# Halving the vector instructions that form the low part of the expert weights, and moving four sums forward

### What is the reference?

```
xn = layernorm(x)                                   # (1024, 256)
q, k, v = xn @ Wq + bq, xn @ Wk + bk, xn @ Wv + bv  # retention, chunk by chunk, with a running state
scores = softmax(xn @ gate_w.T)                     # 64 experts, the best 6 of each token, shares renormalised
gu  = xn @ w_gate_up[e].T                           # per expert: 2 x 176 columns, gate and up
act = silu(gu[:, :176]) * gu[:, 176:] * share
routed = sum over the six experts of act @ w_down[e].T
shared = silu(xn @ sg.T) * (xn @ su.T) @ ws_down.T
out = x + retention + routed + shared
```

### What was edited?

`w_low` becomes two instructions, one for each half of the columns (which are the two halves of the contraction). In `expert_dve` the first half of tile t+2 stays at the head; the second stands behind `scol` and ahead of `gcol`. `wlo_sb` counts halves, and PE waits for each half ahead of the one matmul that uses it. `bias_kv` becomes 16 instructions of half the size, one in every third tile from tile 16 on instead of eight in every fourth, and the two waits on `kvb_ready` count to 16. In `LAST_SUMS` the sums of all four pairs move forward by one place, `finish` of pairs 0 and 1 with them; `finish` of pair 2 keeps its place.

```
-            def w_low(t, k):
-                dve.wait_ge(whi_sb, t + 1)
-                if not (isinstance(t, int) and t < 2):
-                    dve.wait_ge(gu_ps, t - 1)
-                V.tensor_tensor(rr(w_lo[:, k % 2, :]), w1_sb[:, k % RING, 0:4 * F], w_hi[:, k % 4, :],
+            def w_low(t, k, h):
+                if h == 0:
+                    dve.wait_ge(whi_sb, t + 1)
+                    if not (isinstance(t, int) and t < 2):
+                        dve.wait_ge(gu_ps, t - 1)
+                cols = slice(h * 2 * F, (h + 1) * 2 * F)
+                V.tensor_tensor(rr(w_lo[:, k % 2, cols]), w1_sb[:, k % RING, cols], w_hi[:, k % 4, cols],
                                 ALU.subtract).then_inc(wlo_sb, 1)
...
-            def bias_kv(c):
-                part = kv[:, c, :] if isinstance(c, int) else kv[:, bass.ds(c, 1), :].rearrange("p a h -> p (a h)")
-                V.tensor_tensor(part, part, bkv_sb[:], ALU.add).then_inc(kvb_ready, 1)
+            def bias_kv(n):
+                cols = slice((n % 2) * H, (n % 2 + 1) * H)
+                part = kv[:, n // 2, cols]
+                V.tensor_tensor(part, part, bkv_sb[:, cols], ALU.add).then_inc(kvb_ready, 1)
...
                 if ahead:
-                    w_low(t + 2, t + 2)
+                    w_low(t + 2, t + 2, 0)
...
                 V.scalar_tensor_tensor(scol[:, t:t + 1], place, -1.0, pad[:, t:t + 1], ALU.add, ALU.add)\
                     .then_inc(scol_ready, 1)
+                if ahead:
+                    w_low(t + 2, t + 2, 1)
...
-            PIECES_FROM, BIAS_FROM, BIAS_EVERY = 6, 16, 4
+            PIECES_FROM, BIAS_FROM, BIAS_EVERY = 6, 16, 3
...
-            LAST_SUMS = [[], [], [], [(sum_parts, 0)], [(finish, 0), (sum_parts, 1)], [(finish, 1), (sum_parts, 2)],
-                         [(finish, 2), (sum_parts, 3)], [(finish_one, 6)]]
+            LAST_SUMS = [[], [], [(sum_parts, 0)], [(finish, 0), (sum_parts, 1)], [(finish, 1), (sum_parts, 2)],
+                         [(sum_parts, 3)], [(finish, 2)], [(finish_one, 6)]]
...
-                for n, (a, b, ready) in enumerate(((xT, w_hi, None), (xT_lo, w_hi, xlo_sb), (xT, w_lo, wlo_sb))):
+                for n, (a, b, ready) in enumerate(((xT, w_hi, None), (xT_lo, w_hi, xlo_sb), (xT, w_lo, None))):
                     if ready is not None:
                         pe.wait_ge(ready, t + 1)
                     for h in range(NG):
+                        if n == 2:
+                            pe.wait_ge(wlo_sb, t * NG + (h + 1))
```

More of the change, by code:

```diff
@@ L630, in _ @@
             act_e.wait_ge(y_ps, n_ov + TILES)
-            act_e.wait_ge(kvb_ready, NC)
+            act_e.wait_ge(kvb_ready, 2 * NC)
             act_e.wait_ge(shared_in, 96)
@@ L883, in extra_indices @@
                 link(indices(lst, pad[:, E + n:E + n + 1], gidx[:, E + n:E + n + 1]))
-            def bias_kv(c):
-                part = kv[:, c, :] if isinstance(c, int) else kv[:, bass.ds(c, 1), :].rearrange("p a h -> p (a h)")
-                V.tensor_tensor(part, part, bkv_sb[:], ALU.add).then_inc(kvb_ready, 1)
+            def bias_kv(n):
+                cols = slice((n % 2) * H, (n % 2 + 1) * H)
+                part = kv[:, n // 2, cols]
+                V.tensor_tensor(part, part, bkv_sb[:, cols], ALU.add).then_inc(kvb_ready, 1)
             pieces = (extra_expert, extra_base, extra_select, extra_place, extra_hot, extra_hot_rest)
-            w_low(0, 0)
+            for h in range(NG):
+                w_low(0, 0, h)
             dve.wait_ge(kv_ps, NC)
@@ L894, in _ @@
             dve.wait_ge(zero_ready, 3)
-            w_low(1, 1)
+            for h in range(NG):
+                w_low(1, 1, h)
             gate_up(0, 0, rows[:, 0, H:H + 1])
@@ L934, in _ @@
                     pieces[t - PIECES_FROM](0, link)
-                if t >= BIAS_FROM and (t - BIAS_FROM) % BIAS_EVERY == 0 and (t - BIAS_FROM) // BIAS_EVERY < NC:
+                if t >= BIAS_FROM and (t - BIAS_FROM) % BIAS_EVERY == 0 and (t - BIAS_FROM) // BIAS_EVERY < 2 * NC:
                     bias_kv((t - BIAS_FROM) // BIAS_EVERY)
@@ L962, in ov_body @@
                 extra_weight(0, 0, olink)
-                w_low(j + TILES, 0)
+                for h in range(NG):
+                    w_low(j + TILES, 0, h)
                 x_low(j + TILES, 0)
@@ L1272, in _ @@
                     if m == 3:
-                        pe.wait_ge(kvb_ready, NC)
+                        pe.wait_ge(kvb_ready, 2 * NC)
                         pe.wait_ge(y_sb, n_ov + TILES)
```

### Where does the old version spend its time?

How to read it: one execution, slowest core, us unless ns; L and a number is a source line. 1 busy time by engine, 2 the same in 40 slices (tenths; PEclk the granted TensorE clock), 3 DMA queues, 4 the chain that set the end, 5 groups by cost and what they waited for, 6 DMA issues and landing times.

```text
span 267.2 us, 5950 instructions
## 1 busy us (share of the span) xinstructions
PE 248.3 (93%) x1602; PEld 211.9 (79%) x1602; DVE 190.3 (71%) x513; ACT 166.3 (62%) x469; POOL 173.1 (65%) x149
## 2 busy tenths in 40 slices
PE   8797778699999999999999899989989999999994
PEld 6563556599889999999999789979875455899994
DVE  3949956677997887888788577677752744645996
ACT  1278716588778888888888778778843564522411
POOL 5185855856777878787878777878777787700000
PEclk9999999999999999999999999999999999999997
DMA  6998931899888799889889879889944421159922
GB/s 198 311 381 274 316 99 51 274 323 278 291 298 243 236 295 297 308 264 284 265 265 296 289 259 281 291 257 304 347 166 129 170 76 71 65 182 412 373 71 79
DMA packets 27131, 64.59 MB, mean 242 GB/s; under 512 B 5940, under 2 KB 13340, under 8 KB 26592
## 3 DMA queue, kind: packets, MB, share of 16 engines
q1 hardware_dynamic: 19440, 47.88, 54.6%
q0 software_dynamic: 7664, 16.41, 18.5%
HBM read 58.53 MB, written 11.01 MB: 260 GB/s over the span
## 4 chain that ended last, share of the span: by engine, by line
PE 60%; DVE 16%; DMA 11%; issue 5%; ACT 3%; POOL 3%; SPq 0%; DVEq 0%; POOLq 0%; ACTq 0%
PE ps L1189 16%; DMA long_slab<-table,gcol 9%; PE ps L1217 8%; PE ps L1218 8%; PE ps L1287 8%; PE ps L1175 4%; PE ps L1199 4%; PE ps L1343 2%; DVE one_hots L765 2%; PE ps L1313 2%; POOL long_slab L466 2%; DVE sgu_slab L1000 2%; DMA x_slab<-in_x 2%; PE ps L1298 1%; DVE one_hots L776 1%
## 5 line engine op out<-in xcount | busy, mean ns | idle before, releaser
L466 POOL DMA_INDIRECT long_slab<-table,gcol x65 | 75.5, 1162 | 25.6 <-issue 15.4
L1189 PE MATMUL ps<-w_split,xT_both 128*128 128x352 f32 x390 | 86.6, 355 | 1.6 <-ACT xT_both L562 1.4
L1189 PEld LDWEIGHTS ps<-w_split,xT_both 128*128 128x128 f32 x390 | 66.5, 189 | 6.7 <-issue 2.1
L819 DVE TENSOR_TENSOR w_split<-w_ring,w_split 128x704 fp32r<-128x704 f32 x65 | 57.7, 887 | 0.7 <-ACT w_split L556 0.6
L482 POOL DMA_INDIRECT parts<-long_slab,scol x39 | 46.0, 1179 | 11.9 <-issue 9.5
L556 ACT CAST w_split<-w_ring 128x704 fp32r<-128x704 f32 x65 | 51.0, 784 | 0.0
L811 DVE SCALAR_TENSOR_TENSOR act_slab<-ps,long_slab,sg 128x176 f32<-128x176 f32 x64 | 25.6, 400 | 29.9 <-ACT sg L568 29.8
L1217 PE MATMUL ps<-w_ring,act_slab 128*128 128x256 f32 x130 | 38.9, 381 | 0.0
L1218 PE MATMUL ps<-w_slab,act_slab 128*128 128x256 f32 x130 | 38.7, 379 | 0.0
L824 DVE TENSOR_TENSOR xT_both<-ps,xT_both 128x256 fp32r<-128x256 f32 x65 | 27.0, 416 | 4.7 <-ACT xT_both L562 4.7
L1175 PE MATMUL ps<-k,long_slab 128*128 128x128 f32 x130 | 25.1, 274 | 4.8 <-DMA long_slab<-table,gcol 4.1
(11 more groups left out here) (173 smaller groups left out, 393.6 us busy)
## 6 DMA issues: line engine op xcount, KB each, us to landing
w_ring<-in_w SPq DMA_DIRECT2D x65, 480.0 KB, 3.8
w_slab<-in_w SPq DMA_DIRECT2D x65, 48.0 KB, 4.8
w_split<-parts SPq DMA_DIRECT2D x2, 1536.0 KB, 7.6
long_slab<-parts SPq DMA_DIRECT2D x2, 1536.0 KB, 12.0
long_slab<-table,gcol POOLq DMA_INDIRECT x65, 5.1
x_slab<-in_x SPq DMA_DIRECT2D x4, 256.0 KB, 3.7
table<-long_slab POOLq DMA_DIRECT2D x1, 1024.0 KB, 9.3
end_of_ring<-in_x SPq DMA_DIRECT2D x1, 1024.0 KB, 6.0
```

The lines of the kernel that those rows point to most:

```text
L466: pool.indirect_dma_start(out=rows[:, r, :], out_offset=None, in_=table, in_offset=bass.IndirectOffsetOnAxis(ap=gcol[:, r:r + 1], axis=0), ...
L819: V.tensor_tensor(rr(w_lo[:, k % 2, :]), w1_sb[:, k % RING, 0:4 * F], w_hi[:, k % 4, :], ALU.subtract).then_inc(wlo_sb, 1)
L1189: ins = mm(ps[2 + k % 2][:, 0:2 * F], rr(a[:, k % 2, h * P:(h + 1) * P]), rr(b[:, k % (2 if b is w_lo else 4), h * 2 * F:(h + 1) * 2 * F]) ...
```

### How fast was the old version?

| | us |
|---|---|
| median of 3 runs | 270.67 (267.95 to 272.41) |
| the profiled execution, its own time | 269.09 |
| its span, first to last instruction | 267.2 |
| PE busy | 248.3 (93% of the span) |
| DVE busy | 190.3 (71%) |
| ACT busy | 166.3 (62%) |
| POOL busy | 173.1 (65%) |

### What happened to the run time?

The kernel now needs 1.5% less time.

The changed kernel takes 268.04 us, the median of 20 executions (263.56 to 272.13, and one of 509.2); the kernel before takes 269.9 in as many beside it. By these medians 1.9 us are gained; 1.6 were forecast. The ratio is 0.9845, with an interval of 0.9813 to 0.9878: 1.55%, or 4.2 us. It counts only executions that are at most 1.5% above the fastest of their kernel, and of the changed kernel's 20 those are 8, of the old one's 16, so that 4.2 us is the gain of the faster ones alone. Why its times lie so far apart is half of what follows.

What follows compares the result with a forecast made beforehand. PE, at 2.27 us a tile, waits for gathers late because `w_low` holds POOL; weights limit next. Profiled: 269.09 - 1.2 (loop) - 0.4 (end) = 267.5; median: 270.67 - 1.6 = 269.1 us, range 265.8 to 272.4.

Steps and rivals of the forecast that it cites:

- POOL: Expert loop: halves hold POOL's starts less, 1.49 to 1.38 us an instruction; lag stops growing, PE's 3.0 us of gather waits vanish.
- Two halves on DVE: DVE in the loop: 514 ns per half; 74 ns more work a tile, hidden by idle time; at most 0.5 us in tiles 6 to 11.
- The new wait on PE: PE's sixth weight load, first to need the second half: 0.18 us to spare, no stall; other end 0.1 us a tile.
- the rival of a late second half: PE's sixth weight load waits for the half in some 62 tiles; at 0.1 us each 273.5 us; chance 0.10.
- the pair held for a whole instruction: A running POOL instruction holds DVE's second half, 0.7 us in some 40 tiles, about 295 us; chance 0.02.
- The end: Behind the loop: sums need not wait for parts, one addition instead of two follows ACT's last copy; 0.4 us gained.
- What the freed POOL costs the weights: Loop's weight stream: 5 POOL instructions run ahead of the last weights, delaying them 0 to 1.7 us, taken as 1.2.
- loop term: Expert loop: 1.5 us at load 63, less 1.2 for later weights, plus the last gather wait of 0.86: 1.2 us gained.
- weights do not slow down: Rival on the loop's weight stream: no delay from POOL, gain up to 2.8 us, with the end 3.2, 267.5 us; chance 0.18.
- POOL not freed: Rival: POOL stays held in the loop, parts come at 242.4, first sum waits 2.4 us on DVE; 270.7 us; chance 0.15.

Runs made afterwards that it cites:

- the halves side by side: Changed kernel with the second half of `w_low` right behind the first at the head of the tile: 266.22 us, ratio 0.9867.
- three loads on their way: Changed kernel with three weight loads in flight instead of two (`LOOP_PACE = 3`): 265.53 us, ratio 0.9816.
- the memset's wait taken out: Kernel before with the sums moved forward and the retention's running states in memory of their own: 276.12 us, ratio 1.0203.
- the sums alone: Kernel before with only the order of the sums changed, `w_low` in one piece: 273.8 us, ratio 1.0129.
- own states: Kernel before with the retention's running states in memory of their own, so their memsets need not wait for scatters: 269.82 us, ratio 0.9968.
- lighter loads: Kernel before with the loads of experts 16 to 63 leaving out the first 128 rows of their down weights: 272.95 us, ratio 1.0073.
- old loop, three loads: Kernel before with three weight loads in flight instead of two: 272.86 us, ratio 1.0104.
- three loads and own states: Kernel before with three weight loads in flight and the retention's running states in memory of their own: 268.92 us, ratio 0.9963.

### Why was the prediction right or wrong?

**POOL: right.** 1.36 us an instruction against a forecast of 1.38, a lag of 2.0 us at tile 36 (up to 3.4 earlier, where under 2 was forecast), waits for rows gone behind tile 40. The Trainium skill's page SBUF — State Buffer, section "SBUF: two separate sides", gives the port pair that DVE and GpSimd share to whichever instruction starts first, one of DVE with two inputs in SBUF or one of GpSimd, for its whole length. On DVE's side the runs agree: POOL is held by one instruction of DVE and gets in ahead of the next (1.072 us with the halves side by side). On POOL's side they don't: none of the 130 halves took over 0.6 us beside indirect DMAs of 1.07.

**Two halves on DVE: right.** 516 ns, as the median of 130, for an estimate of 514. Tiles 8 to 11, with the index pieces, are 0.4 us longer in all; 0.5 was the allowance.

**The new wait on PE: right.** No row of PE's waits names L821; the rival of a late second half falls, and so does the pair held for a whole instruction.

**The end: right in the trace.** From the first shared product (203.61) to the end of DVE's last row (264.98) are 61.4 us; before, they were 61.8. To the end of the span it is 0.6 us instead of the 0.4 forecast.

**What the freed POOL costs the weights: the step that failed, by its size.** The prediction's loop term had 1.5 us of room at load 63, called the most that could be gained ahead of it, less 1.2 for the freed POOL, and 0.86 behind it: 1.2 us. Both figures were read from one execution, as if the stream came alike in all. Even in that one the room was 1.1 us: load 63 was whole at 189.35, and ACT took it at 190.44. And the stream doesn't come alike: over 47 steps, 2.65 or 2.80 us a step make 7 us. The runs show in its place a loop gain that hangs on the execution: 4.5 us (152.1, the mean of the four old loops with two loads, to 147.6) where the weights are early, 3.1 at the step of before's trace (2.72), and below nothing where they are late. Against the three old loops whose weights were early too it is 2.3 to 4.0 us. The 4.2 us of the ratio fit the first of these: with early weights the changed kernel takes 265.4 and 265.5 us, 4.8 and 4.2 less than the kernel before beside it. That its own faster executions are those with early weights is inferred, since none of them under 266.5 us was traced. The rival "weights do not slow down" describes them, and its 3.2 us are the nearer figure.

The forecast of the median, 1.6 us, came close to the 1.9 measured by luck. The six changed loops in the table with two loads average 150.9 us and the four old ones 152.1, 1.2 us apart as forecast; but the six reach from 147.6 to 154.3, a mixture of large gains and none, and not a gain that was capped at 1.2 in each.

The price of 1.2 us on the stream is neither shown nor excluded. The stream got later by 2.4 us on average at load 63 (190.2 in six traces, 187.8 in four), more than my 0 to 1.7, but the ranges overlap (186.3 to 192.6 and 184.6 to 189.3). The Trainium skill's page DMA: Bandwidth & Descriptors, section "SWDGE vs HWDGE vs iDMA", has each engine go round its queues in turn, from which the prediction worked out 1.7. The averages agree with it in direction, and no trace shows it by itself; three loads on their way show that the stream could have been faster beside the same POOL queue.

**A wait outside of the window I read.** I took the waits from 55 us on. PE lost 1.1 us to the first gathers just ahead of it:

```profile
52.69 0.44 PE L1175 MATMUL ps<-k,long_slab 128*128 128x128 f32 x2 [1.12 <-DMA long_slab<-table,gcol]
```

The first gathers were held by whole `w_low` as well: the second and the fourth took 1.58 and 1.60 us, with the halves 1.20 and 1.00. This belongs to the gain, as 3.0 + 1.1 of waits for rows in before's trace. Over all traces PE's waits for gathered rows are 1.5 to 4.1 us in the seven of the old loop, and 0 to 0.8 in the thirteen with halves.

**The rival "POOL not freed" was priced too low.** I let the moved sums cost about nothing when parts come late. With the memset's wait taken out they cost 6.3 us, and the trace shows two waits of DVE, PE's wait behind them and the lower clock. The 1.3% of the sums alone can't be put down to that: its one trace lost its time to the memset's wait and the lower clock behind it. Without the halves the edit to the sums costs time; behind them it gives 0.6 us.

**POOL's backlog behind the loop was missed.** The end was worked out as if POOL mattered to it through parts alone. The memset's wait costs the old kernel 3.0 to 3.4 us in three of the four traces that have it, and nothing in the profile that I read (in the kernel before as it is, the run with own states gains 0.3%, within its interval); the halves remove it.

**Open:** why the stream's step differs from one execution of a kernel to the next, why the loop starts anywhere from 47.4 to 49.8 us, why the scatters ahead of the memset land late in some executions, and where the slower executions of the sums alone (up to 278.6) lose their time; only its fastest was traced.

### What carries over to other kernels?

Halve a two-input instruction of DVE that holds POOL's starts, before looking for a better place for it: the halves alone did it here, even side by side. Before taking a lead of a stream from one trace as the room for a gain, ask how far it differs between executions, and raise the loads on their way if that is what holds it; here that paid little before POOL was freed (0.9963 at best). A queue that is behind (POOL's here) should be followed to every buffer that it frees late, also past the loop, before another edit is made that needs those buffers sooner.

### What was not expected of the hardware?

PE's clock did not answer alike to like waits. Behind 3.4 us (sums alone) the granted clock was 0.71 in the 5 us from 210 on, behind 3.0 us (old kernel, lighter loads) 0.76, behind 3.2 us (old loop, three loads) 1.00 in the same stretch, and behind 2.76 us near the end 0.63 and 0.69. In the old kernel with three loads and own states it was 0.63 from 260 to 265, where PE's only wait behind 250 us was 0.38 us. The runs don't show what tells them apart.
